# Shorter sorting work ahead of the experts in a fused graph kernel, and a new split of its scatters

### What is the reference?

```python
x = x + gnn0(layernorm(x), edge_index)       # one gathered row per node, mixed by a softmax over 4 heads
x = x + ffn0(layernorm(x), edges0)           # 32,768 edges score the nodes (segment softmax), 2 of 4 experts per node
x = x + gnn1(layernorm(x), edge_weight, ...) # relu(segment_sum(transformed[type, src] * weight, dst)), 50,000 edges, 8 relations
x = x + ffn1(layernorm(x))                   # 2 of 8 experts per node
```

### What does the change do?

Six things are done. (1) The second list is counted by a row reduction of the one-hots on VectorE and four small matmuls; each block's positions come from a scan along the row that starts at the row's own offset, and a predicated copy puts them into one row `pos`, where before two matmuls per block, a scan of their result, a multiply and a reduction did this. (2) In the first list the counts of eight columns are accumulated in one PSUM row by matmuls that write all later columns of the group; the prefix runs over 25 x 32 group totals, and the look-up adds the part within the group by one matmul more for seven of eight columns. (3) The norms of `val` and `score` move from VectorE to ScalarE (a scale and a shift). (4) The transposed tiles of `score` are kept in `XT` as input of the experts, and the second norms and transposes are gone. (5) The shares c1 to c4 become 64, 48, 56 and 224 (before: 80, 80, 48 and 184). (6) The stores of `val` and the loads of two experts are issued from the sync queue, the loads earlier.

```diff
-        for key, n in (("c1", 80), ("c2", 80), ("c3", 48), ("c4", CC - 208)):
+        for key, n in (("c1", 64), ("c2", 48), ("c3", 56), ("c4", CC - 168)):
...
+            for t in range(NT):
+                sp.wait_ge(s("val_copied"), t + 1)
+                sp.dma_start(tab_val[t * P:(t + 1) * P, :], rows[:, t % 2, 0:D + HEADS]).then_inc(s(f"val_out{t % 2}"), 16)
+            sp.wait_ge(s("left_copied"), NT)
+            sp.dma_start(tab_left.rearrange("(t p) h -> p t h", p=P), left_all[:]).then_inc(s("left_out"), 16)
+            load_expert(0)
+            load_expert(1)
...
+            def val_norm(t):
+                if t >= 2:
+                    act.wait_ge(s("tp_val"), t - 1)
+                act.activation(xn[:, t % 2, :], X[:, t, :], ACT.Identity, bias=shift[:, t:t + 1], scale=rstd[:, t:t + 1]).then_inc(s("xn_val"), 1)
...
             def score_turned(t):
                 act.wait_ge(s("tp_score"), t + 1)
-                if t >= 2:
-                    act.wait_ge(s("prod_score"), t - 1)
-                act.copy(xTs[:, t % 2, :, :], ps[t % 2][:, 0:D].rearrange("p (k n) -> p k n", k=KT)).then_inc(s("xT_score"), 1)
+                act.copy(XT[:, :, t * P:(t + 1) * P], ps[t % 2][:, 0:D].rearrange("p (k n) -> p k n", k=KT)).then_inc(s("xT_score"), 1)
...
-                act.copy(lane_cnt.rearrange("p b c -> p c b")[:, g * 8:g * 8 + 8, :],
-                         ps[4 + g % 2][:, 0:8 * NB].rearrange("p (c b) -> p c b", b=NB)).then_inc(s("lane_kept"), 1)
+                act.copy(within[:, g, :], ps[4 + g % 2][:, 0:7 * NB]).then_inc(s("lane_kept"), 1)
+                act.copy(group_tot[:, :, g], ps[4 + g % 2][:, 7 * NB:8 * NB]).then_inc(s("lane_kept"), 1)
...
-                        mm = pe.matmul(ps[4 + g % 2][:, q * NB:(q + 1) * NB], hot_lane[g % 2][:, q // 4, :, q % 4], hot_blk[:, g * 8 + q, :], start=True, stop=True)
+                        mm = pe.matmul(ps[4 + g % 2][:, q * NB:8 * NB].rearrange("p (k b) -> p k b", b=NB), hot_lane[g % 2][:, q // 4, :, q % 4],
+                                       hot_blk[:, g * 8 + q, :].unsqueeze(1).to_broadcast([P, 8 - q, NB]), start=(q == 0), stop=(q == 7))
...
-                        pe.matmul(o, hot_turn[g % 2][:, q, :], pre_parts[:, c, 0:NB], start=True, stop=False)
-                        pe.matmul(o, hot_turn[g % 2][:, q, :], pre_parts[:, c, NB:2 * NB], start=False, stop=False)
+                        pe.matmul(o, hot_turn[g % 2][:, q, :], pre_parts[:, g, 0:NB], start=True, stop=False)
+                        pe.matmul(o, hot_turn[g % 2][:, q, :], pre_parts[:, g, NB:2 * NB], start=False, stop=False)
+                        if q > 0:
+                            pe.matmul(o, hot_turn[g % 2][:, q, :], within[:, g, (q - 1) * NB:q * NB], start=False, stop=False)
                         mm = pe.matmul(o, same[g % 2][:, q, :], hot_blk[:, c, :], start=False, stop=True)
...
-            for t in range(NT):
-                pe.wait_ge(s("xn_moe"), t + 1)
-                if t >= 2:
-                    pe.wait_ge(s("xT_moe"), t - 1)
-                for k2 in range(KT):
-                    mm = pe.transpose(ps[t % 2][:, k2 * P:(k2 + 1) * P], xn[:, t % 2, k2 * P:(k2 + 1) * P], ident[:])
-                mm.then_inc(s("tp_moe"), 1)
-            pe.wait_ge(s("xT_moe"), NT)
...
+                ch(red(row_cnt[:], ohv, AX.X, ALU.add))
...
-                dve.tensor_tensor_scan(chunk[:, n % 2, :], ps[4 + n % 2 * 2][:, 0:CC], bz[:, 0:CC], 0.0, ALU.add, ALU.add).then_inc(s("scanned"), 1)
...
-                dve.scalar_tensor_tensor(out=cnt[:, n, :], in0=chunk[:, n % 2, :], scalar=badj[:, n:n + 1], in1=ps[5 + n % 2 * 2][:, 0:CC],
-                                         op0=ALU.add, op1=ALU.add).then_inc(s("placed"), 1)
+                dve.tensor_tensor_scan(chunk[:, n % 2, :], ohv[:, n, :], bz[:, 0:CC], badj[:, n:n + 1], ALU.add, ALU.add).then_inc(s("scanned"), 1)
...
+                dve.copy_predicated(pos, ohv[:, n, :].bitcast(mybir.dt.uint16), chunk[:, n % 2, :]).then_inc(s("placed"), 1)
...
-                ch(tt(cnt, cnt, ohv, ALU.mult))
-                pos = chunk[:, 0, :]
-                ch(red(pos, cnt.rearrange("p b c -> p c b"), AX.X, ALU.add))
...
-                ch(dve.tensor_tensor_scan(prefix[:, 1:NB * CB + 1], flat_cnt, flat_cnt, 0.0, ALU.add, ALU.max))
+                ch(dve.tensor_tensor_scan(prefix[:, 1:NB * EG + 1], flat_tot, flat_tot, 0.0, ALU.add, ALU.max))
...
-                for c0 in range(0, CB, 64):
-                    ch(tsc(pp[:, c0:c0 + 64, 0, :], pre[:, c0:c0 + 64, :], lane_off[:, 0:1], None, ALU.add))
+                ch(tsc(pp[:, :, 0, :], pre, lane_off[:, 0:1], None, ALU.add))
+                ch(dve.scalar_tensor_tensor(out=pp[:, :, 1, :], in0=pre, scalar=lane_off[:, 0:1], in1=pp[:, :, 0, :], op0=ALU.add, op1=ALU.subtract))
...
-            for t in range(NT):
-                if t >= 2:
-                    dve.wait_ge(s("tp_moe"), t - 1)
-                tsc(xn[:, t % 2, :], X[:, t, :], mean[:, t:t + 1], rstd[:, t:t + 1], ALU.subtract, ALU.mult).then_inc(s("xn_moe"), 1)
```

More of the change, by code:

```diff
@@ L122, in graph_layers @@
         ident_b = sb("ident_b", [P, P], BF16)
+        ident_h = sb("ident_h", [P, P], F16)
+        row_cnt = sb("row_cnt", [P, NB])
+        row_cnt_b = sb("row_cnt_b", [P, 2, NB], BF16)
+        shift = sb("shift", [P, NT])
         pay = sb("pay", [P, CB, EDGE])
@@ L195, in bucket_parts @@
             ohv = part(0, NB, C, dt=BF16)
-            cnt = part(NB * C // 2, NB, C)
-            assert NB * C // 2 * 3 <= 14720
+            assert NB * C // 2 <= KT * NT * P
             di, si, ti = (part(edges_at + q * C, C, dt=I32) for q in range(3))
@@ L200, in bucket_parts @@
             pk, addr = part(pk_at, C, ROW), part(pk_at, C, ROW, dt=I32)[:, :, 3]
-            return ohv, cnt, pk, di, si, ti, addr, wi
+            return ohv, pk, di, si, ti, addr, wi
         bnum = sb("bnum", [P, NB])
@@ L209, in graph_layers @@
         bz = sb("bz", [P, 512])
-        prod = part(0, BIG_TILES * D)
-        mixed_v = part(BIG_TILES * D, BIG_TILES, HD)
+        B0 = 10752
+        prod = part(B0, BIG_TILES * D)
+        mixed_v = part(B0 + BIG_TILES * D, BIG_TILES, HD)
         rel_rows = part(0, 16, D)
[L213 to L220, removed]
+        EG = CB // 8
+        hot_blk = part(B0, CB, NB, dt=F16)
+        within = part(B0 + CB * NB // 2, EG, 7 * NB, dt=F16)
+        TOT = B0 + CB * NB // 2 + EG * 7 * NB // 2
+        group_tot = part(TOT, NB, EG)
+        PREFIX = TOT + NB * EG
+        prefix = part(PREFIX, NB * EG + 1)
+        PARTS = PREFIX + NB * EG + 2
+        pre_parts = part(PARTS, EG, 2 * NB, dt=F16)
+        SAME = PARTS + EG * NB
+        same = [part(SAME + u * 4 * P, 8, P, dt=F16) for u in range(2)]
         chosen_pre = part(SAME + 8 * P, 8, NB)
@@ L223, in graph_layers @@
         lane_b = part(LANES, CB, dt=F16)
-        blk_b = part(LANES + CB // 2, CB, dt=BF16)
+        blk_b = part(LANES + CB // 2, CB, dt=F16)
         edge_pos = part(LANES + CB, CB)
@@ L234, in ring @@
             return flat.bitcast(dt).rearrange("p (a b) -> p a b", b=b)
-        hot_lane = [quads(got[:], u * 4 * P, P, BF16) for u in range(2)]
-        hot_turn = [ring(got[:], (2 + u) * 4 * P, 8, P, BF16) for u in range(2)]
+        hot_lane = [quads(got[:], u * 4 * P, P, F16) for u in range(2)]
+        hot_turn = [ring(got[:], (2 + u) * 4 * P, 8, P, F16) for u in range(2)]
         place_lane = [quads(pay[:], u * 4 * P, P, F16) for u in range(2)]
@@ L265, in graph_layers @@
         half = KT * F0 * P
+        assert R0 == KT * NT * P and R0 + 4 * half <= B0
         w1v[0] = [part(R0 + u * 2 * half, KT, F0 * P) for u in range(2)]
@@ L355, in graph_layers @@
         C_AT, C_NEXT = {}, 0
-        for key, n in (("c1", 80), ("c2", 80), ("c3", 48), ("c4", CC - 208)):
+        for key, n in (("c1", 64), ("c2", 48), ("c3", 56), ("c4", CC - 168)):
             C_AT[key], C_NEXT = C_NEXT, C_NEXT + n
         assert C_NEXT == CC
-        STAGES = [("val", BIG_TILES * 2, 32, NB), ("c1", 16, 16, 80), ("start", 16, 16, NB), ("c2", 16, 16, 80), ("src", 16, 16, CB),
-                  ("c3", 16, 16, 48), ("sum", 16, 16, NB), ("c4", 16, 16, CC - 208), ("rel", 16, 16, TC)]
+        STAGES = [("val", BIG_TILES * 2, 32, NB), ("c1", 16, 16, 64), ("start", 16, 16, NB), ("c2", 16, 16, 48), ("src", 16, 16, CB),
+                  ("c3", 16, 16, 56), ("sum", 16, 16, NB), ("c4", 16, 16, CC - 168), ("rel", 16, 16, TC)]
         SLOTS = {name: slots for name, slots, step, n in STAGES}
@@ L384, in slot_free @@
             return START[key][j % SLOTS[key]] + STEP[key] * (j // SLOTS[key])
-        BW = 14
-        assert CC % BW == 0 and NB * BW <= 512 and CC <= 512
-        assert NB % 4 == 1
+        assert CC <= 512
         parts = bucket_parts(CC, 14720, PK_C)
-        chunk = part(14720 + 4 * CC, 4, CC)
+        chunk = part(14720 + 4 * CC, 2, CC)
+        pos = part(14720 + 6 * CC, CC)
         bh = part(14720 + 8 * CC, CC, dt=BF16)
@@ L398, in _ @@
```

(155 more changed lines are left out.)

14 lines of the change are left out of this document (4 added, 10 removed).

### What does the profiler show before the change?

The page is one execution under the profiler, slowest core; times in us unless marked ns, Lnnn a source line. Parts: engine busy times, 40 slices in busy tenths (PEclk is TensorE's granted clock), DMA queues, the critical chain, the costliest instruction groups (busy, mean ns, idle before and its releaser), DMA issues.

```text
span 2277.7 us, 27639 instructions
## 1 busy us (share of the span) xinstructions
PE 1735.6 (76%) x7432; PEld 1169.1 (51%) x7432; DVE 1053.6 (46%) x2303; ACT 455.9 (20%) x936; POOL 1349.3 (59%) x1312
## 2 busy tenths in 40 slices
PE   3613279799999910499848889889965599999996
PEld 1413156478778710244323333334425488888885
DVE  6886889841111172756236666566665411111110
ACT  0313555332222200122100000000002133333331
POOL 0077887777777784777757777777740133333332
PEclk9855589799999965699955655665555699999998
DMA  6211000112222106364243333333352366666664
GB/s 149 56 50 16 2 3 3 51 31 62 54 62 43 44 22 190 103 215 166 85 127 105 105 105 105 106 104 106 104 106 80 123 194 195 194 192 195 193 194 130
DMA packets 200709, 237.48 MB, mean 104 GB/s; under 512 B 65309, under 2 KB 161250, under 8 KB 200322
## 3 DMA queue, kind: packets, MB, share of 16 engines
q1 hardware_dynamic: 123842, 141.22, 19.5%
q0 software_dynamic: 56592, 78.82, 15.6%
q10 hardware_dynamic: 20208, 16.62, 2.2%
HBM read 167.19 MB, written 68.25 MB: 103 GB/s over the span
## 4 chain that ended last, share of the span: by engine, by line
POOL 46%; PE 25%; issue 15%; DVE 7%; DMA 5%; ACT 0%; DVEq 0%; SPq 0%; POOLq 0%; ACTq 0%
POOL rec_c L586 17%; POOL arena L620 13%; POOL pay L602 11%; PE psum L1145 10%; PE psum L1157 10%; DMA arena<-tab_rel,arena 4%; PE psum L1111 1%; DVE arena L1504 1%; POOL tab_start L595 1%; POOL arena L608 1%; POOL left L578 1%; POOL got L576 1%; PE psum L974 1%; PE psum L1135 1%; PE psum L1010 1%
## 5 line engine op out<-in xcount | busy, mean ns | idle before, releaser
L1111 PE MATMUL psum<-arena,hot 128*128 128x256 f32 x832 | 457.8, 662 | 104.0 <-DMA arena<-tab_rel,arena 83.4
L586 POOL DMA_INDIRECT rec_c<-arena x392 | 440.0, 1122 | 119.5 <-issue 119.5
L620 POOL DMA_INDIRECT arena<-tab_rel,arena x416 | 393.3, 946 | 142.9 <-issue 106.3
L1111 PEld LDWEIGHTS psum<-arena,hot 128*128 128x128 f32 x832 | 199.2, 295 | 362.7 <-DVE hot L1550 146.7
L602 POOL DMA_INDIRECT pay<-tab_src,src_sorted x256 | 242.6, 948 | 78.0 <-issue 78.0
L642 POOL DMA_INDIRECT acc_out<-arena,slot_ids x64 | 101.9, 1592 | 283.2 <-DVE arena L1864 185.4
L1550 DVE TENSOR_SCALAR hot<-psum,arena 128x128 f32<-128x128 f32 x416 | 170.2, 410 | 179.9 <-PE psum L1111 168.7
L1145 PE MATMUL psum<-arena 128*128 128x256 f32 x1024 | 228.9, 383 | 0.8 <-ACT arena L844 0.8
L1157 PE MATMUL psum<-arena 128*128 128x256 f32 x1024 | 226.3, 380 | 0.0
L1145 PEld LDWEIGHTS psum<-arena 128*128 128x128 f32 x1024 | 196.8, 192 | 27.8 <-ACT arena L844 1.2
L1157 PEld LDWEIGHTS psum<-arena 128*128 128x128 f32 x1024 | 192.6, 191 | 24.4
(11 more groups left out here) (357 smaller groups left out, 1853.7 us busy)
## 6 DMA issues: line engine op xcount, KB each, us to landing
arena<-in_L_ffn_W SPq DMA_DIRECT2D x64, 1024.0 KB, 5.4
tab_rel<-arena SPq DMA_DIRECT2D x104, 256.0 KB, 2.4
tab_y<-arena ACTq DMA_DIRECT2D x20, 640.0 KB, 3.4
arena<-tab_y SPq DMA_DIRECT2D x20, 640.0 KB, 9.0
arena<-tab_rel,arena POOLq DMA_INDIRECT x416, 2.7
rec_c<-arena POOLq DMA_INDIRECT x392, 2.3
arena<-in_L_ffn_W SPq DMA_DIRECT2D x8, 512.0 KB, 5.7
pay<-tab_src,src_sorted POOLq DMA_INDIRECT x256, 2.4
```

Of the source, the lines that this page charges most:

```text
L586: pool.indirect_dma_start(rec_c, bass.IndirectOffsetOnAxis(ap=pk[:, c, 3:4].bitcast(I32), axis=0), pk[:, c, :], None).then_inc(slot, 16)
L620: pool.indirect_dma_start(rel_rows[:, j % 16, :], None, tab_rel, bass.IndirectOffsetOnAxis(ap=index_rel[:, j:j + 1], axis=0)).then_inc(slo ...
L1111: pe.matmul(ps[q % 4][:, 0:D], hot[:, q % 4, :], rel_rows[:, w * 8 + q, :], start=True, stop=True).then_inc(s("rel_spread"), 1)
```

### How long did it take before?

| | |
|---|---|
| median of 3 runs | 2279.61 us |
| the profiled execution, own time | 2279.48 us |
| its span | 2277.7 us |
| PE busy | 1735.6 us (76%) |
| DVE busy | 1053.6 us (46%) |
| ACT busy | 455.9 us (20%) |
| POOL busy | 1349.3 us (59%) |
| chain that ended last | POOL 46%, PE 25%, issue 15%, DVE 7%, DMA 5% |

### Did it help?

The edit saved 0.76% of the run time.

The changed kernel takes 2262.38 us, the median of four runs (2261.64 to 2263.17), against 2279.82 us for the kernel before (2279.02 to 2280.07): a ratio of 0.9924, 95% interval 0.9907 to 0.9941. It is faster by 17.4 us, under 1% of the time but clear of the spread; 2272 was forecast, in a range of 2245 to 2296.

A forecast was written before the change was run, and what follows sets the result against it. Two chains decide in turn: VectorE and TensorE up to the join, then segment sums, gathers and GpSimd's last scatters. Join 57 us earlier, 52 us given back, about 5 left: 2272 us predicted, range 2245 to 2296.

The forecast's parts named there:

- the sum of the shorter sorting work, 57 us: Ahead of the join of the two chains: the shorter first chain on VectorE and TensorE brings the join about 57 us earlier.
- running sum and its split over 800 instead of 6,400 counts: First list's counting: running sum from 13.5 us to about 1.7, split from 11.7 to 1.5, its twin by half as much; about 27 us.
- second norms and transposes gone: Ahead of the experts: 10.8 us busy and 5.2 us idle go, 16 us gained.
- first stage, mix and scores up to the count: Scans stop waiting for TensorE, VectorE loses 11.1 us of score norms and 10.1 of waits, first stage shortens: 24 us estimated.
- extra matmuls in the look-up, longer ones in the count: On TensorE, nearly full in the look-up: seven more matmuls per group there, longer ones in the counting; estimated cost 10 us.
- every microsecond ahead of the join reaches the end: From join to end: the join's 57 us count in full against the 52 us given back; about 5 us remain.
- 40 scatters at 1.307 us give 52 us back: GpSimd, second list's last share, on the path: it grows from 184 to 224 scatters, costing 52 us; slightly less if cheaper after relational matmuls.
- GpSimd will stand idle before the join: GpSimd ahead of the join: it idles there instead, as the last share of scatters grows; no size given.
- norms on ScalarE might stretch the first stage: Strongest counter-case: ScalarE stretches the first stage, look-up matmuls make TensorE the bound; join gains only 40 us, about 2291 us.

### Why the forecast held, and which terms were off

**The main cause, as it was foreseen.** The kernel became 17.4 us faster, 2279.82 to 2262.38. The change brought the join of two chains forward by 65.3 us (the start of the segment softmax on VectorE went from 809.05 to 743.80 us), and it gave back 50 us by moving 40 more scatters of the second list behind that join (the last share took 290.7 us instead of 240.5). The difference, about 15 us, is what arrives where the `rel` gathers start: 1164.57 us before, 1149.23 after. Behind that point nothing changed: to the end of the span it is 1113.1 us before and 1112.2 after. Both halves are shown by runs. With the old split of the scatters in the changed kernel the time was 2216.22 us, 46 us less than its 2262.38 and 62 less than the 2278.62 of the old kernel run beside it; with the new split alone in the old kernel it was 2328.04 us, 49 us more than that. The forecast said 2272, a gain of 7.6 us. The time is well inside its range, but the gain is over twice as large: some 8 us more from the sum below and 2 from the price of a scatter.

Behind the list comes a tail that neither the forecast nor the change touched. On the sync queue the load of the finished list stands ahead of the last twelve stores of the relational products. SyncE's timeline after the change:

```profile
1134.51 0.32 SPq L509 DMA_DIRECT2D arena<-rec_c  x1
1134.88 10.85 SPq L512 DMA_DIRECT2D tab_rel<-arena  x12
```

The products had ended on TensorE at 1065.9 us, and the `rel` gathers wait 16.0 us for these stores. No run put the load behind them, so what that is worth is open.

**Step: the sum of the shorter sorting work, 57 us.** It was 65: all the work ahead of the join, term by term:

| term | forecast | measured |
|---|---|---|
| running sum and its split over 800 instead of 6,400 counts | 27 us | 27.4 us |
| second norms and transposes gone | 16 us | 15.8 us |
| first stage, mix and scores up to the count | 24 us | 20.6 us (24.3 up to the mix, -3.6 behind it) |
| extra matmuls in the look-up, longer ones in the count | -10 us | -4.7 and +5.9 us |

The first two were sizes read from rows of the kernel before and came out to within half a microsecond.

The third came near its size by luck. The forecast built it largely on 11.1 us of score norms and 10.1 us of waits that would leave VectorE. They left, and the mix and the scores still took 3.6 us longer (99.4 to 103.0 us): ScalarE now does the norms, the weights of the next mix stand behind them in its queue, and VectorE's waits for those weights grew from 7.2 to 16.3 us, the last wait for the scores from 3.7 to 9.1. What gave the microseconds was the stretch ahead of the mix, which starts 24.3 us earlier: there VectorE lost a multiply and a reduction of 28 us in all, and the first gathers start 18.9 us earlier. No run moved the score norms back alone, so their share is read from the trace.

The mis-sized term is the last. The forecast counted the longer matmuls of the count as a cost. VectorE's idle time in that loop named TensorE as the releaser, but TensorE itself waited for ScalarE, whose copies of the counts out of PSUM filled the loop. TensorE's waits before, 231 to 261.6 us (us in total, times, longest):

```profile
PE psum L873 <- ACT arena L746: 14.9, 30, 0.7
```

The groups by line of ScalarE in the count, before, 231 to 259 us:

```profile
L746 ACT CAST arena<-psum 128x200 bf16<-128x200 f32 x30 | 27.4, 1217 | 15.2 <-PE psum L873 15.2
```

After, 210 to 234 us:

```profile
L790 ACT CAST arena<-psum 128x175 f16<-128x175 f32 x31 | 9.5, 306 | 24.8 <-PE psum L913 24.8
L791 ACT COPY arena<-psum 128x25 f32<-128x25 f32 x30 | 6.4, 213 | 0.0
```

One copy of 200 values, written across columns as bf16, took 1,217 ns, one every 0.91 us; the change writes 175 of them in a row as fp16 in 306 ns and 25 more across as fp32 in 213. Which of these differences made the old copy dear, no run separates. So the longer matmuls came with a faster loop, not a slower one: 24.7 instead of 30.6 us from its first one-hots to the scan. TensorE's granted clock there was 0.50 of full speed before, its lower level (1.2 GHz), with TensorE busy 12.6 of 28.0 us; after, it was 0.90, mostly the upper one (2.4 GHz), with 20.6 of 24.0 us busy. The clock did not set the old pace: a group's eight matmuls took 0.42 us, and then TensorE waited 0.49 us for ScalarE. The 4.7 us that the look-up loop lost fit the seven added matmuls per group (TensorE was busy 125.7 of 135.0 us there before, 132.1 of 140.0 after), but no run took them out, so this price was only argued.

**Step: every microsecond ahead of the join reaches the end.** Right. With the second norms and transposes put back into the changed kernel it took 2277.27 us, 14.9 more, for a stretch ahead of the experts that grew by 14.9 (30.3 to 45.2 us).

**Step: 40 scatters at 1.307 us give 52 us back.** Right in kind, a little too dear: the added scatters are the last ones and run after the relational products have ended (1065.9 us after the change, when the list is done only at 1132), and cost 1.24 us each where the new split was tried alone. The forecast had named this as the way in which more would remain. That the ended products are what makes them cheaper is argued from this order alone.

**Step: GpSimd will stand idle before the join.** Right: it waits 29.1 us for the sorted sources, where it waited for nothing before. It also waits 24.4 us for the segment sums, but that wait stands behind the join, and 20.6 us of it were there before. These 53.5 us are where the 40 scatters would have fitted: with the old split in the changed kernel both waits are gone. The source gathers then start 37.6 us later and the join stays, but only just: their last one is issued at 739.22 us, when the last result of the experts (738.62) is out as well.

**Step: norms on ScalarE might stretch the first stage.** In the first stage they did not; in the scores, as said above, ScalarE did hold VectorE up. A norm costs ScalarE 616 ns in the first stage where VectorE took 408, but ScalarE had room there. With the norms of that stage on VectorE again the kernel took 2269.58 us, 7.2 more. The Trainium skill, in "ScalarE: Activation LUTs", section "What ACT_TABLE_LOAD costs", gives an activation with immediate operands as 186 ns plus 0.833 ns per element and some 93 ns for each operand that is a column of the partitions; for 256 elements and two such operands that makes an estimate of 585 ns; the trace's 616 is 5% above it.

### What carries over to other kernels?

When work fills gaps of a queue beside a longer chain, split it anew each time that chain gets shorter, and read from the trace which side of the join the filler stands on: here the sorting gained 65 us and the new split returned 50 of them. Work taken off a busy engine is worth nothing where the engine that takes it over makes the first one wait. A wait named after one engine is followed one step further: the engine named can itself be waiting for a third. Price a moved item at the place where it lands, not by the mean of the group that it joins.

### What did the runs show of the hardware?

In these traces a scatter that GpSimd issues while VectorE runs a long operation within SBUF ends only after that operation. GpSimd's timeline of the kernel before, during the long scan (261.66 to 275.15 us):

```profile
260.68 0.96 POOL L586 DMA_INDIRECT rec_c<-arena  x1 [0.30 <-issue]
261.94 13.98 POOL L586 DMA_INDIRECT rec_c<-arena  x1 [0.30 <-issue]
```

In the kernel after, the scan of 1.83 us at 235.14 meets a scatter of 2.15 us. In the kernel before, an operation of 8.69 us on two tensors (from 828.78 us) meets a scatter of 8.31, and one on a single tensor, 1.58 us from 276.07, a scatter of 2.27. Beside four comparisons of 1.82 us that read one operand from PSUM (223.65 to 231.07 us) the scatters took their usual 0.96. The Trainium skill, in "SBUF — State Buffer", section "SBUF: two separate sides", tells of ports that VectorE and GpSimd share and that one of them holds for a whole instruction; the rows agree with it. The stall itself was off the path: in the old kernel with the new split the source gathers started 29.6 us earlier (433.26 instead of 462.85 us), and the join stayed at 808.8 us.
